# Writing out the remaining loops over batches and groups in a windowed-attention, top-k cross-attention and SwiGLU block

## The chip, the cores and the metric

The kernel runs on one core of one Trainium2 chip. The metric is the time of one execution on the device, in microseconds. A core has five engines with an instruction stream each: TensorE (PE in the profile, its weight loads PEld), VectorE (DVE), ScalarE (ACT), GpSimd (POOL) and SyncE (SP), which issues every transfer of this kernel. They meet through semaphores alone.

## The reference

Input x is 4 batches of 512 rows of 256 channels; a context has 4 batches of 1601 rows. What is computed, for 16 heads of 16 channels:

```python
m = silu(mod) @ w_ada + b_ada            # nine shifts, scales and gates
h = ln(x) * (1 + sc_msa) + sh_msa
x = x + g_msa * self_attn(h)             # rolled by 64, windows of 128 rows
h = ln(x) * (1 + sc_mca) + sh_mca
x = x + g_mca * topk_cross_attn(h, ctx)  # softmax over the 16 largest of 1601 scores
h = ln(x) * (1 + sc_mlp) + sh_mlp
x = x + g_mlp * ((silu(a) * b) @ w_m2 + b_m2)   # a, b = h @ w_m1 + b_m1, 1024 columns each
```

## The kernel before, in words

The program has six stages, each a block with one function for every engine; between two of them all engines meet. The order in an engine's function is the order of its work, and counts on semaphores (`at(count)`) are the waits.

1. **Modulation**: the nine vectors, once.
2. **Projections** (lines 436 to 608), over the 4 batches `b`: TensorE turns the context and the normed rows (`psX`), multiplies them with the weights (`psP`, `psV`); ScalarE adds biases; VectorE and GpSimd split each of the 12 products `j` of a batch into three bf16 parts (`Pt`, lines 350 to 368); SP writes each with three transfers to DRAM (line 376), from two buffers in turn. Line 357 waits until the transfers of product j-2 have landed.
3. **Self-attention** (lines 646 to 873), over 16 groups of 4 units: scores, maxima, shifted scores (`psB`), exponentials (line 789, ScalarE), product with the values (`psO`), and the copy `OL` (line 794) that SP stores.
4. **Query stage** (lines 1316 to 1418), over batches: `divide_vector` (reciprocal, line 424), output projection, residual (lines 400, 404), norm (lines 291 to 308), query projection and its split.
5. **Cross-attention** (lines 884 to 1312), 64 steps, written out already.
6. **MLP** (lines 1464 to 1610), over batches: GpSimd adds the parts of the next batch's attention (`add_parts`, line 1453) after a bias (`add_bias`, lines 127 and 131), VectorE divides, TensorE multiplies (lines 1584 and 393), ScalarE takes silu (line 1561).

In stages 2, 3, 4 and 6 most engines run a hardware loop (`Fori`) whose counter is a register, and the last pass is written out behind it: on PE, DVE and SP three passes in the loop and one behind it in stages 2 and 6 (SP in stages 4 and 6 two in the loop), ACT and POOL in stage 2 all four in the loop. Self-attention has four groups to a pass, three passes in the loop, one behind. In a loop every wait count, every address of a transfer and every slice `xs[:, b]` comes from a register, so register instructions stand before the wait, the transfer or the operation that uses them. The two helpers that decide this:

```python
def batches(eng, body):                      # line 463
    with eng.Fori(0, B - 1) as b:
        body(b, True)
    body(B - 1, False)

def groups(eng, body):                       # line 677
    with eng.Fori(0, NG // NS - 1) as i:
        for k in range(NS):
            body(NS * i + k, k, i, NS)
    for k in range(NS):
        body(NG - NS + k, k, NG // NS - 1, NS - 1 - k)
```

Of the kernel before, what the change touches and what calls it, by code (L numbers as in the profile page):

```python
# [44 lines left out]
def build(nc, x, cond, ctx, w_ada, b_ada, w_qkv, b_qkv, w_so, b_so, w_q, b_q, w_kv, b_kv,  # L45
# [14 lines left out]
    with ExitStack() as top:  # L60
# [375 lines left out]
        with ExitStack() as s:  # L436
# [25 lines left out]

            def batches(eng, body):

                with eng.Fori(0, B - 1) as b:
                    body(b, True)
                body(B - 1, False)

            @block.sync
            def _(sp):  # L470
# [26 lines left out]
            @block.gpsimd  # L497
            def _(pool):
                pool.wait_ge(s_begun, 1)

                nc.gpsimd.memset(vhc[KLAST // 32 * 32:P, :, NK - 1, :], 0.0).then_inc(s_z, 1)
                pool.wait_ge(s_z, at(1))
                with pool.Fori(0, B) as b:
                    norm_pool(pool, t, b)
                    for j in range(J):
                        split_pool(pool, f, b, J, j, width[j], isq[j])
# [28 lines left out]
            @block.scalar  # L535
            def _(act):
                act.wait_ge(s_begun, 1)
                act.wait_ge(s_we, at(64))
                act.wait_ge(s_bs, at(2))
                act.wait_ge(s_z, at(1))  # L540
                with act.Fori(0, B) as b:
                    for j in range(JC):
                        split_scalar(act, f, b, J, j, width[j], bk[:, j % KC:j % KC + 1], 1.0)
                        if j == 0:
                            act.wait_ge(s_vcd, at(16 * b))
                        for kt in beside(j):
                            act.wait_ge(s_v, at(NV * b + kt + 1))
                            nc.scalar.copy(vhc[0:rows[kt], :, kt, :],
                                           head_major(psV[kt % 2][0:rows[kt], 0:C])).then_inc(s_vc, 1)
                        if j == JC - 3:  # L550
                            norm_scalar(act, t, b, 0, s_v, NV)
                    for j in range(JC, J):
                        i = j - JC
                        split_scalar(act, f, b, J, j, L, bqks[:, i:i + 1], QSCALE if isq[j] else 1.0)
                        if j == JC:
                            act.wait_ge(s_vsd, at(16 * b))
                        for m in beside(j):
                            act.wait_ge(s_v, at(NV * b + m + 1))
                            nc.scalar.copy(vhs[:, :, m - NK, :], head_major(psV[m % 2][:, 0:C])).then_inc(s_vc, 1)
# [86 lines left out]
        with ExitStack() as s:  # L646
# [30 lines left out]
            def groups(eng, body):  # L677


                with eng.Fori(0, NG // NS - 1) as i:  # L680
                    for k in range(NS):
                        body(NS * i + k, k, i, NS)
                for k in range(NS):
                    body(NG - NS + k, k, NG // NS - 1, NS - 1 - k)

            @block.sync
            def _(sp):
# [628 lines left out]
        with ExitStack() as s:  # L1316
# [12 lines left out]
            @block.sync  # L1329
            def _(sp):  # L1330
                set_to_one(sp)
                sp.sem_inc(s_begun, 1)
                sp.dma_start(wso[:, :, :], w_so.rearrange("(k p) n -> p k n", p=P)).then_inc(s_w, 16)
                sp.dma_start(brow[0][:, :], row(b_m2).to_broadcast([P, C])).then_inc(s_w, 16)
                sp.dma_start(wq[:, :, :], w_q.rearrange("(k p) n -> p k n", p=P)).then_inc(s_w, 16)
                sp.dma_start(bq[:, :], column(b_q), allow_slow_non_contiguous=True).then_inc(s_w, 16)
                divide_sync(sp, o, 1, os_d)
                with sp.Fori(0, B - 2) as b:
                    divide_sync(sp, o, b + 2, os_d)
                    for j in range(J):  # L1340
                        split_sync(sp, f, b, J, j, L, qc_d, j, 0, True)
                for b in range(B - 2, B):
                    for j in range(J):
                        split_sync(sp, f, b, J, j, L, qc_d, j, 0, True)
                for k in range(2):
                    sp.wait_ge(f["parted"][k], at(16 * PARTS * B * J // 2))

            @block.gpsimd
            def _(pool):
                pool.wait_ge(s_begun, 2)  # L1350
                norm_pool(pool, t, 0)
                with pool.Fori(0, B - 1) as b:
                    for j in range(J):
                        split_pool(pool, f, b, J, j, L, True)
                    norm_pool(pool, t, b + 1)
                    add_bias(pool, gb, b, 1)
                for j in range(J):
                    split_pool(pool, f, B - 1, J, j, L, True)
                pool.wait_ge(t["xnorm"], at(NT * B))
                add_bias(pool, gb, B - 1, 1)  # L1360

            @block.vector
            def _(dve):
# [7 lines left out]
                    norm_vector(dve, t, b, a["added"], NT * b)  # L1371

                residual(0, True)
                with dve.Fori(0, B - 1) as b:
                    for k in range(KC):
                        divide_vector(dve, o, b + 1, k)
                    for j in range(J):
                        split_vector(dve, f, b, J, j, L, True)
                    residual(b + 1, False)
# [3 lines left out]
            @block.scalar  # L1383
            def _(act):
                act.wait_ge(s_begun, 2)
                act.wait_ge(s_bs, at(1))
                norm_scalar(act, t, 0, 1, f["prod"], J)
                with act.Fori(0, B - 1) as b:
                    for j in range(J):
                        split_scalar(act, f, b, J, j, L, bqs[:, j:j + 1], QSCALE)  # L1390
                    norm_scalar(act, t, b + 1, 1, f["prod"], J)
                for j in range(J):
                    split_scalar(act, f, B - 1, J, j, L, bqs[:, j:j + 1], QSCALE)

            @block.tensor
            def _(pe):
# [14 lines left out]

                output(0, True)
                norm_tensor(pe, t, 0)
                with pe.Fori(0, B - 1) as b:
                    queries(b)
                    output(b + 1, False)
                    norm_tensor(pe, t, b + 1)
# [46 lines left out]
        with ExitStack() as s:  # L1464
# [13 lines left out]
            def _(sp):  # L1478
# [13 lines left out]

                for c in range(QUADS):
                    fetch_part(sp, 1, c)
                with sp.Fori(0, B - 2) as b:
                    for c in range(QUADS):
                        fetch_part(sp, b + 2, c)
                    store(b, J * (b + 1) + NT)
# [5 lines left out]
            def _(pool):  # L1504
                pool.wait_ge(s_begun, 3)
                norm_pool(pool, t, 0)
                with pool.Fori(1, B) as b:
                    pool.wait_ge(t["xnorm"], at(NT * b))
                    add_bias(pool, gb, b - 1, 2)
                    add_parts(pool, b)  # L1510
# [5 lines left out]
            def _(dve):  # L1516
# [29 lines left out]

                dve.wait_ge(s_wl, at(64))
                residual(0, 0, True)
                with dve.Fori(0, B - 1) as b:
                    body(b, True)  # L1550
                body(B - 1, False)

# [1 line left out]
            def _(act):  # L1554
# [8 lines left out]

                act.wait_ge(s_wl, at(64))
                norm_scalar(act, t, 0, 2, s_u, HC)
                with act.Fori(0, B - 1) as b:
                    gates(b)
                    norm_scalar(act, t, b + 1, 2, s_u, HC)
                gates(B - 1)
# [2 lines left out]
            def _(pe):  # L1572
# [32 lines left out]
                pe.wait_ge(s_wl, at(64))  # L1605
                output(0, 0, True)
                norm_tensor(pe, t, 0)
                with pe.Fori(0, B - 1) as b:
                    body(b, True)
                body(B - 1, False)  # L1610

# [24 lines left out]
```

## Time and profile before

| | us |
|---|---|
| median of 3 runs | 1801.54 (1795.81 to 1802.66) |
| the profiled execution | 1802.79 |
| its span | 1801.0 |
| projections, from 37 to 275 | 238 |
| self-attention, from 275 to 444 | 169 |
| query stage, from 444 to 562 | 118 |
| cross-attention, from 562 to 1535 | 973 |
| MLP, from 1535 to the end | 266 |

The profiled execution lies 1.25 us above the median, and its span 1.8 us below its own time. Over the span TensorE is busy 78%, VectorE 72%, GpSimd 58% and ScalarE 57%. A share over the whole span says little here, since the stages have different limits. A row of the timeline gives start, duration, engine, line, operation, what is written and read, how many were merged, and in brackets how long the engine stood idle before it and what ended that. L12 is line 12 of the kernel. A "q" behind an engine's name means its sequencer: register operations, waits and transfer issues stand there.

### The profile page before, as it was taken

What the parts mean: (1) busy time and instruction counts of PE and PEld (TensorE: products, weight loads), DVE (VectorE), ACT (ScalarE), POOL (GpSimd) and SP (SyncE); (2) the same over time, 40 slices, a digit from 0 to 9 for tenths busy, and PEclk for the clock granted to TensorE, in tenths of its full rate; (3) what the DMA queues carried; (4) which work ended last, traced back from release to release, by engine and by line L of the source; (5) the groups of instructions that cost most, each with busy time, mean ns of one, the idle gap of its engine ahead of it and who ended that gap; (6) DMA issues with size and microseconds to landing.
All of it is one profiled execution on the core that took longest, in us unless ns stands there. A gap on an engine that the chain in (4) does not pass through costs nothing. (4 is left out here: it accounts for less than half of the span.)

```text
span 1801.0 us, 36070 instructions
## 1 busy us (share of the span) xinstructions
PE 1412.6 (78%) x10454; PEld 786.2 (44%) x10454; DVE 1288.5 (72%) x6089; ACT 1029.3 (57%) x1509; POOL 1043.7 (58%) x1002
## 2 busy tenths in 40 slices
PE   6787755887453888888888888888888888259998
PEld 3454533675321444444444444444444444125555
DVE  2444434444776999999999999999999996325542
ACT  1232220343012899999999999999999997011111
POOL 0122221113133888998989989889989888234400
PEclk8898885999665899999999999999999999669999
DMA  5666675563225122222222222222222221221200
GB/s 165 184 211 212 189 217 109 132 133 96 96 93 157 32 55 54 54 54 55 53 54 54 54 54 54 54 54 55 58 56 55 55 55 67 103 93 61 102 8 16
DMA packets 240641, 158.15 MB, mean 88 GB/s; under 512 B 145591, under 2 KB 206653, under 8 KB 239933
## 3 DMA queue, kind: packets, MB, share of 16 engines
q1 hardware_dynamic: 240446, 155.95, 32.1%
q8 instruction: 73, 1.20, 0.3%
q14 instruction: 122, 1.00, 0.2%
HBM read 85.38 MB, written 70.53 MB: 87 GB/s over the span
## 5 line engine op out<-in xcount | busy, mean ns | idle before, releaser
L1070 DVE MAX8 cand<-S 128x8 f32<-128x101 f32 (+1 forms) x4096 | 761.9, 248 | 12.3 <-DVEq L1130 8.4
L1186 ACT ACTIVATE W<-psB 128x512 f32<-128x512 f32 (+1 forms) x832 | 467.9, 638 | 71.7 <-PE psB L1259 70.2
L1025 POOL TENSOR_SCALAR N<-S,next 128x1601 bf16<-128x1601 f32 x256 | 411.9, 1609 | 42.7 <-DVE next L1091 22.8
L1029 POOL TENSOR_SCALAR N<-N 128x1601 bf16<-128x1601 bf16 x256 | 390.9, 1527 | 49.2 <-POOL N L1025 39.6
L1168 ACT COPY S<-psS 128x1601 f32<-128x1601 f32 x256 | 389.8, 1523 | 42.0 <-PE psS L1234 30.7
L1256 PE MATMUL psB<-Q,K 99*128 99x512 bf16 (+1 forms) x832 | 320.2, 385 | 31.6 <-POOL N L1029 25.6
L1259 PE MATMUL psB<-negbig,N 128*128 128x128 bf16 (+1 forms) x3328 | 323.0, 219 | 0.0
L1234 PE MATMUL psS<-K,Q 96*128 96x512 bf16 (+1 forms) x1024 | 223.3, 341 | 114.0 <-ACT S L1168 96.6
L1259 PEld LDWEIGHTS psB<-negbig,N 128*128 128x128 bf16 (+1 forms) x3328 | 259.7, 99 | 99.5 <-issue 1.1
L1272 PE MATMUL psO<-W,VO 128*32 128x512 f32 x1536 | 205.4, 607 | 0.7 <-ACT W L1186 0.7
L368 POOL TENSOR_TENSOR Pt<-R,Pt 128x512 bf16<-128x512 f32 (+1 forms) x56 | 58.8, 1049 | 205.6 <-DVE Pt L362 205.6
L1234 PEld LDWEIGHTS psS<-K,Q 96*128 96x128 bf16 x1024 | 85.0, 99 | 204.1 <-ACT S L1168 119.6
L1256 PEld LDWEIGHTS psB<-Q,K 99*128 99x128 bf16 (+1 forms) x832 | 81.3, 98 | 190.1 <-issue 102.4
L357 DVE CAST Pt<-T 128x512 bf16<-128x512 f32 (+1 forms) x56 | 24.7, 442 | 113.5 <-DMA kc_d<-Pt 77.5
L424 DVE RECIPROCAL oR<-oL 128x512 f32<-128x512 f32 x16 | 52.9, 3330 | 65.1 <-POOL oL L1453 65.0
L1561 ACT ACTIVATE SA<-psA,bm 128x512 f32<-128x512 f32 x32 | 22.0, 687 | 133.5 <-PE psU L1584 133.4
L1584 PE MATMUL psA<-hT,wm 128*128 128x512 f32 x128 | 66.6, 646 | 26.6 <-DVE uT L1526 24.9
L1097 DVE TENSOR_SCALAR reach<-cand,next 128x129 bf16<-128x129 f32 x256 | 85.0, 332 | 0.1
L322 ACT ACTIVATE hT<-psX,modT 128x512 f32<-128x512 f32 x24 | 17.4, 775 | 115.0 <-PE psX L315 115.0
L836 PE MATMUL psO<-W,VO 128*64 128x128 f32 x512 | 70.7, 283 | 15.6 <-ACT W L789 15.1
L306 POOL TENSOR_SCALAR ve<-mv 128x4 f32<-128x4 f32 x12 | 2.8, 230 | 131.3 <-DVE mv L295 131.3
L347 ACT ACTIVATE T<-psP,bk 128x512 f32<-128x512 f32 (+1 forms) x32 | 19.0, 595 | 96.2 <-DVE R L360 66.6
(121 smaller groups left out, 1905.2 us busy)
## 6 DMA issues: line engine op xcount, KB each, us to landing
K<-kc_d SPq DMA_DIRECT2D x64, 300.2 KB, 3.0
oc_d<-OL SPq DMA_DIRECT2D x256, 64.0 KB
odd<-oc_d SPq DMA_DIRECT2D x24, 512.0 KB, 4.5
kc_d<-Pt SPq DMA_DIRECT2D x24, 384.0 KB, 3.8
vc_d<-vhc SPq DMA_DIRECT2D x4, 1664.0 KB, 7.0
VO<-vc_d SPq DMA_DIRECT2D x64, 104.0 KB, 3.5
cs<-in_ctx_dram SPq DMA_DIRECT2D x4, 1536.0 KB
kc_d<-Pt SPq DMA_DIRECT2D x24, 256.0 KB, 4.1
```

The source lines that it names most:

```text
L836: mm = nc.tensor.matmul(psO[j // 2][0:4 * HD, w * P:(w + 1) * P], VO[y][:, j * NT + w, :], W[:, j % 2, w * P:(w + 1) * P], start=(j % 2 == ...
L1025: nc.gpsimd.tensor_scalar(N[r][w][:, 0:LC], S[r][w][:, 0:LC], -1.0, next8[r][:, w, 7:8], ALU.mult, ALU.add).then_inc(s_half, 1)
L1029: nc.gpsimd.tensor_scalar(N[r][w][:, 0:LC], N[r][w][:, 0:LC], FAR, 0.0, ALU.min, ALU.max).then_inc(s_pick, 1)
L1070: run = nc.vector.max(cand[:, w, 8 * c:8 * c + 8], S[r][w][:, c * RUN:min(LC, (c + 1) * RUN)])
L1097: nc.vector.tensor_scalar(reach[r][:, w, :, 0:THIRD], cand[:, w, :].rearrange("p (a b) -> p a b", a=3), b[:, 7:8], None, ALU.is_ge).then_i ...
L1168: nc.scalar.copy(S[r][w][:, 0:LC], psS[:, 0:LC]).then_inc(s_ev, 1)
L1186: nc.scalar.activation(W[0:rows[kt], slot(k, kt), :], psB[bank(k, j)][0:rows[kt], :], ACT.Exp).then_inc(s_e, 1)
L1234: mm = nc.tensor.matmul(psS[:, c:c + n], Q[k][0:KROWS, w * P:(w + 1) * P], K[k][0:KROWS, c:c + n], start=True, stop=True)
L1256: nc.tensor.matmul(psB[y][0:m, :], K[k % NS][0:CROWS, kt * P:kt * P + m], Q[k % NS][0:CROWS, :], start=True, stop=True)
L1259: mm = nc.tensor.matmul(psB[y][0:m, w * P:(w + 1) * P], N[r][w][:, kt * P:kt * P + m], negbig[:, :], start=False, stop=True, skip_group_ch ...
L1272: mm = nc.tensor.matmul(psO[c:c + 2 * HD, :], VO[k % NS][:, kt, :], W[:, slot(k, kt), :], start=(g == 0), stop=(g == NG - 1), skip_group_c ...
L1584: mm = nc.tensor.matmul(ps[j % 2][:, :], wm1[:, k, c:c + P], t["hT"][:, k, :], start=(k == 0), stop=(k == KC - 1))
```

## The change

Every `Fori` becomes a Python `range`. The counter is a number when the program is built, so each pass has instructions of its own, with counts and addresses as constants. The operations on data, their order on each engine, the waits that they need, buffers and semaphores are the same; register operations and branches of the loops are gone. Cross-attention had no loop.

```diff
 def batches(eng, body):
-    with eng.Fori(0, B - 1) as b:
-        body(b, True)
-    body(B - 1, False)
+    for b in range(B):
+        body(b, b < B - 1)
...
 def groups(eng, body):
-    with eng.Fori(0, NG // NS - 1) as i:
-        for k in range(NS):
-            body(NS * i + k, k, i, NS)
-    for k in range(NS):
-        body(NG - NS + k, k, NG // NS - 1, NS - 1 - k)
+    for g in range(NG):
+        body(g, g % NS, g // NS, min(NS, NG - 1 - g))
...
-                with pool.Fori(0, B) as b:
+                for b in range(B):
                     norm_pool(pool, t, b)
...
-                with act.Fori(0, B) as b:
+                for b in range(B):
                     for j in range(JC):
...
-                with sp.Fori(0, B - 2) as b:
+                for b in range(B - 2):
                     divide_sync(sp, o, b + 2, os_d)
...
-                with dve.Fori(0, B - 1) as b:
+                for b in range(B - 1):
                     for k in range(KC):
                         divide_vector(dve, o, b + 1, k)
...
-                with pool.Fori(1, B) as b:
+                for b in range(1, B):
                     pool.wait_ge(t["xnorm"], at(NT * b))
```

The other loops of the query stage and the MLP (PE, ACT, DVE, SP, POOL) change in the same way.

ScalarE at the start of self-attention, before: the loop's entry, the load of the table that holds the exponential, and the first groups. Register operations show as REGISTER_ALU and ISA.

```order
L680 UNCONDITIONAL_BRANCH
L680 ISA
L788 REGISTER_ALU
L789 ACT_TABLE_LOAD
L789 ACTIVATE W<-psB 128x512
L788 REGISTER_ALU
L789 ACTIVATE W<-psB 128x512
L793 ISA
L794 COPY OL<-psO 64x512
```

The same place now:

```order
L778 UNCONDITIONAL_BRANCH
L785 ACT_TABLE_LOAD
L785 ACTIVATE W<-psB 128x512 x2
L790 COPY OL<-psO 64x512
L785 ACTIVATE W<-psB 128x512 x2
L790 COPY OL<-psO 64x512
```

The table load stood inside the loop body, so it ran with each of the three passes; now it stands once, ahead of all groups. The MLP's silu (line 1561) changes likewise.

GpSimd in the MLP stage, before, one pass of its loop:

```order
L1507 UNCONDITIONAL_BRANCH
L1507 ISA
L125 REGISTER_ALU
L127 ISA
L127 TENSOR_TENSOR gb<-gate,brow 128x256
L129 REGISTER_ALU
L131 ISA
L131 TENSOR_TENSOR xs<-xs,gb 128x1024
L1448 ISA
L1453 TENSOR_TENSOR oU<-oU,odd 128x1024
L1453 TENSOR_TENSOR oL<-oL,odd 128x1024
```

And now, the same operations:

```order
L127 TENSOR_TENSOR gb<-gate,brow 128x256
L131 TENSOR_TENSOR xs<-xs,gb 128x1024
L1449 TENSOR_TENSOR oU<-oU,odd 128x1024
L1449 TENSOR_TENSOR oL<-oL,odd 128x1024
L1449 TENSOR_TENSOR oU<-oU,odd 128x1024
```

The five register operations ahead of the adds are gone, the adds follow in the old order.

SP in the projections, before, the transfers of the first product of a batch in the loop:

```order
L371 ISA
L376 ISA
L376 DMA kc_d<-Pt 128x3x512
L376 ISA
L376 DMA kc_d<-Pt 128x2x512
L376 ISA
L376 DMA kc_d<-Pt 128x512
L371 REGISTER_ALU
```

Now:

```order
L145 DMA cs<-in_ctx_dram 128x12x256
L147 DMA cs<-in_ctx_dram 65x256
L376 DMA kc_d<-Pt 128x3x512
L376 DMA kc_d<-Pt 128x2x512
L376 DMA kc_d<-Pt 128x512
```

Between two transfers nothing is left; each ISA row was the work on an address.

## Rows read from the trace of the kernel before

**Rows 1.** Busy time of PE, PEld, DVE, ACT, POOL by stretch; clock; DMA.

```profile
562.00:1535.00 973.00, 838.32 (x7744) 415.88 (x7744) 915.01 (x5452) 868.88 (x1215) 856.76 (x770) 0.98 0.24 58
1535.00:1801.00 266.00, 199.20 (x616) 117.47 (x608) 102.91 (x156) 32.22 (x44) 69.15 (x38) 0.86 0.18 61
```

**Rows 2.** Timeline of ScalarE, self-attention, groups in the loop: start, us, what.

```profile
333.26 0.58 ACT L794 COPY OL<-psO 64x512 f32<-64x512 f32 x1 [2.69 <-PE psO L836]
341.70 0.58 ACT L794 COPY OL<-psO 64x512 f32<-64x512 f32 x1 [2.69 <-PE psO L836]
342.30 1.28 ACT L789 ACT_TABLE_LOAD   x1
347.02 0.58 ACT L794 COPY OL<-psO 64x512 f32<-64x512 f32 x1 [2.34 <-PE psO L836]
```

**Rows 3.** Timeline of ScalarE, self-attention, groups written out.

```profile
411.42 0.58 ACT L794 COPY OL<-psO 64x512 f32<-64x512 f32 x1 [2.70 <-PE psO L836]
419.90 0.58 ACT L794 COPY OL<-psO 64x512 f32<-64x512 f32 x1 [2.76 <-PE psO L836]
```

**Rows 4.** Line 376 on SP: duration ns min/median/max, first and last start.

```profile
L376 SPq FUSED_REGOPS  x102: 37/37/57, 55.0 to 504.0; - x102
L376 SPq DMA_DIRECT2D kc_d<-Pt x96: 344/373/1710, 55.2 to 251.6; - x96
```

**Rows 5.** Timeline of VectorE, projections: batch 2 (loop), batch 3 (written out).

```profile
183.35 0.43 DVE L357 CAST Pt<-T 128x512 bf16<-128x512 f32 x1 [3.60 <-DMA kc_d<-Pt]
191.12 0.20 DVE L357 CAST Pt<-T 128x65 bf16<-128x65 f32 x1 [2.87 <-DMA kc_d<-Pt]
...
238.35 0.43 DVE L357 CAST Pt<-T 128x512 bf16<-128x512 f32 x1 [4.47 <-DMA kc_d<-Pt]
246.24 0.20 DVE L357 CAST Pt<-T 128x65 bf16<-128x65 f32 x1 [3.58 <-DMA kc_d<-Pt]
```

**Rows 6.** As rows 1: two passes of the loops of projections and of self-attention.

```profile
106.00:221.00 115.00, 86.09 (x299) 56.97 (x299) 50.30 (x113) 28.22 (x62) 27.12 (x28) 0.84 0.68 207
341.00:411.00 70.00, 59.41 (x645) 48.81 (x643) 31.39 (x41) 28.33 (x50) 11.16 (x49) 1.00 0.61 135
```

**Rows 7.** Transfer queues from 106 to 221 us: packets, MB, share of 16 engines.

```profile
q1 hardware_dynamic: 27981, 23.83, 67.6%
```

**Rows 8.** The same from 562 to 1535 us.

```profile
q8 instruction: 62, 1.02, 0.4%
```

**Rows 9.** The same from 232.6 to 234.1 us.

```profile
q8 instruction: 1, 0.02, 5.4%
```

**Rows 10.** Timeline of SP's queue from 232.6 us.

```profile
232.31 2.12 SPq L376 DMA_DIRECT2D kc_d<-Pt  x2
```

**Rows 11.** Timeline of VectorE: residual and norm, query stage (written out).

```profile
459.77 0.42 DVE L400 TENSOR_TENSOR tmp<-psV,gate 128x256 f32<-128x256 f32 x1
464.72 1.38 DVE L299 TENSOR_SCALAR xn<-xs,mv,rs 128x256 f32<-128x256 f32 x4 [1.56 <-POOL rs L308]
```

**Rows 12.** The same in the MLP stage (in the loop).

```profile
1671.06 0.42 DVE L400 TENSOR_TENSOR tmp<-psV,gate 128x256 f32<-128x256 f32 x1
1676.31 1.38 DVE L299 TENSOR_SCALAR xn<-xs,mv,rs 128x256 f32 x4 [1.71 <-POOL rs L308]
```

**Rows 13.** Timeline of GpSimd, MLP stage: bias in the loop.

```profile
1678.05 0.73 POOL L127 TENSOR_TENSOR gb<-gate,brow 128x256 f32<-128x256 f32 x1 [1.89 <-DVE xn L299]
1678.97 2.35 POOL L131 TENSOR_TENSOR xs<-xs,gb 128x1024 f32 x1 [0.19 <-POOL gb L127]
```

**Rows 14.** The same, written out behind the loop.

```profile
1729.48 0.73 POOL L127 TENSOR_TENSOR gb<-gate,brow 128x256 f32<-128x256 f32 x1 [1.73 <-DVE xn L299]
1730.29 2.36 POOL L131 TENSOR_TENSOR xs<-xs,gb 128x1024 f32<-128x1024 f32 x1
```

**Rows 15.** Timeline of TensorE, MLP stage, batch 1.

```profile
1658.95 2.88 PE L1584 MATMUL psA<-hT,wm 128*128 128x512 f32 x4 [2.36 <-DVE uT L1526]
1664.18 1.93 PE L1584 MATMUL psA<-hT,wm 128*128 128x512 f32 x4
```

More of the change, by code:

```diff
@@ L1351, in _ @@
                 norm_pool(pool, t, 0)
-                with pool.Fori(0, B - 1) as b:
+                for b in range(B - 1):
                     for j in range(J):
@@ L1373, in _ @@
                 residual(0, True)
-                with dve.Fori(0, B - 1) as b:
+                for b in range(B - 1):
                     for k in range(KC):
@@ L1387, in _ @@
                 norm_scalar(act, t, 0, 1, f["prod"], J)
-                with act.Fori(0, B - 1) as b:
+                for b in range(B - 1):
                     for j in range(J):
@@ L1413, in _ @@
                 norm_tensor(pe, t, 0)
-                with pe.Fori(0, B - 1) as b:
+                for b in range(B - 1):
                     queries(b)
@@ L1494, in _ @@
                     fetch_part(sp, 1, c)
-                with sp.Fori(0, B - 2) as b:
+                for b in range(B - 2):
                     for c in range(QUADS):
@@ L1548, in _ @@
                 residual(0, 0, True)
-                with dve.Fori(0, B - 1) as b:
+                for b in range(B - 1):
                     body(b, True)
@@ L1565, in _ @@
                 norm_scalar(act, t, 0, 2, s_u, HC)
-                with act.Fori(0, B - 1) as b:
+                for b in range(B - 1):
                     gates(b)
@@ L1607, in _ @@
                 norm_tensor(pe, t, 0)
-                with pe.Fori(0, B - 1) as b:
+                for b in range(B - 1):
                     body(b, True)
```

## The prediction

> **What bounds the kernel now.** I read the share of busy time by stretch first, then the timeline of the engines at the loops, comparing a pass in the loop with the pass written out behind it: the old kernel holds its own control experiment. Rows 1 show two facts. Cross-attention takes 973 of the span's 1801 us, with VectorE busy 915 of them; it had no loop and is not touched. So the change acts on the other 828 us at most. And in the MLP stage no engine is full (PE 199 of 266 us): there a chain through several engines sets the time, in which a register operation of 40 to 60 ns can count. In the projections VectorE waits before line 357 for transfers: two steps of j take 7.77 us in the loop and 7.89 us written out [rows 5], although in the loop SP has a register operation of 37 ns and an address move ahead of each transfer [rows 4]. So there the transfers decide, not their issue.
>
> **Self-attention: the table load.** A pass in the loop begins with a load of 1.28 us on ScalarE. The copies OL follow each other by 8.44 / 2 = 4.22 us inside a pass; across the load it is 347.02 - 341.70 = 5.32 us [rows 2]. The excess is 1.10 us. The load ran three times; the first lies ahead of the stage's work and stays, the other two go: **-2.2 us**. ScalarE is on the path here, since the row before the load is a wait for PE and PE in turn needs W. What is late next: nothing, the period returns to 4.22 us. Against that, a full group written out takes 419.90 - 411.42 = 8.48 us [rows 3], 0.04 us more than in the loop. I can't name the reason, so I take it as found, for 11 groups: **+0.4 us**. The branches back cost nothing visible beyond the load: the pass boundary at 411.42, which has no load behind it, is followed by a normal period.
>
> **Residual and norm.** From the third product with the gate (line 400) to the normed rows (line 299) it takes 464.72 - 459.77 = 4.95 us written out [rows 11] and 1676.31 - 1671.06 = 5.25 us in the loop [rows 12]: 0.30 us, which is the register work at lines 400, 404, 293 and 297. In the query stage VectorE is the chain, three passes: -0.9 us. The bias of GpSimd follows in two operations: the wait before line 127 ends after 1.89 us in the loop and 1.73 us written out, and line 131 starts 0.92 against 0.81 us later [rows 13, 14]. VectorE stands while line 131 runs in the query stage, so the 0.1 us counts there: -0.3 us. Query stage: **-1.2 us**. The registers of line 426, 355 and 356 lie under running operations, and I cost them at nothing; if that cover went, it would be a saving of 0.1 us each, not a loss.
>
> **MLP.** The cycle is residual, norm, bias, add_parts with two rounds of transfers, reciprocal, line 1526, TensorE. TensorE stands 2.36 us for it in batch 1 [rows 15], and batch 2 is built alike. A pass thus shortens by 0.30 + 0.16 + 0.11 us, well below the 2.36 us that could be had before TensorE itself binds. Two passes with the residual's part, three with the bias's: 2 x 0.30 + 3 x 0.27 = **-1.4 us**. The last residual lies beside TensorE's work and gives nothing. SP's two issues in a round lose their register work (37 ns and a move each [rows 4]), but the second transfer lands behind the first; bounds are 0 and twice 0.07 us for each of 4 rounds in the loop, and I take 0, after rows 5. The load of silu's table (line 1561; of the size of that in rows 2) ran in all three passes too, but VectorE waits for its reciprocal anyway, so it is hidden and its removal worth nothing.
>
> **Projections.** The norm stands in the loop three times; of the 0.30 us some 0.2 belong to it (the rest is the residual): **-0.6 us**. SP's registers: 0, by rows 5; the other bound takes 0.07 us for each of the 3 transfers, in 6 splits per buffer and batch, in three batches: -3.8 us.
>
> **What the change adds: instructions to fetch.** In cross-attention PE ran 2 x 7744 = 15,488 matmuls and weight loads [rows 1], and its instruction queue, q8, moved 62 packets [rows 8]: one for some 250. From 106 to 221 us, two passes of the projections' loop, only the data queue moved anything [rows 7]: a body held in the loop is not fetched again. Written out, those two passes hold 598 such instructions and the two of self-attention 1,288 [rows 6]: 2.4 and 5.2 packets. The MLP has 1,224 for four batches [rows 1], so 2.4 for two, and the query stage fewer than one. That is 10 or 11 more packets for PE. Does one cost? At 232.6 us one such packet was moved [rows 9], and SP's two issues from 232.31 us took 2.12 us [rows 10] instead of some 0.9, at a median of 0.37 us for one [rows 4]; the longest, 1.71 us, is one of them. So a packet that meets SP's issue in a crowded queue delays it by 1.3 us. The bounds for 2.4 packets are 0 (none meets an issue, or the queue is full anyway) and 3.1 us. SP issues for less than half of that time, and not every delay reaches VectorE: I take **+1.0 us**. In self-attention and in the MLP an issue has slack or is rare: 0, the cover being the loads ahead by four groups; without it, 1.3 us each. The Trainium skill, "Runtime: NRT & Kernel Launch", section "Instruction fetch mechanics", says that a crossing from one block of instructions to the next costs little and is mostly hidden. By that rule this term would be 0 and the sum 1.0 us lower; rows 9 and 10 speak against it where the queues are full.
>
> **Sum.** -2.2 + 0.4 - 1.2 - 1.4 - 0.6 + 1.0 = -4.0 us. Against the profiled execution: 1802.79 - 4.0 = 1798.8 us. The median shown lies 1.25 us below that execution, so I forecast **1797.5 us** for the median. A measurement of this kernel can tell about 0.5% (9 us) from no change; the forecast is a gain of 0.2%, and no difference by that measure.
>
> **Rivals.**
> 1. *Straight code frees more than the registers* (faster). Three things would come together: SP's issue counts after all (-3.8 us), no packet meets an issue (-1.0), and TensorE's clock stays high. After its wait TensorE ran four matmuls in 2.88 us and, two groups later, in 1.93 us [rows 15]: 0.95 us lost, on two such groups in each of two batches, 3.8 us. The clock's share of the stage is 0.86 [rows 1], so there is room. Total -4.0 - 8.6 = -12.6, or 1788.9 us. For: a shorter wait may keep the clock up. Against: rows 5, and that the wait shrinks by 0.57 of 2.36 us only.
> 2. *Fetching stalls the engines* (slower). If each packet stopped its engine or the path for 1.3 us, PE's 10.5 would cost 13.7 us, and the other four engines, whose code is copied too, half as much again, 6.9 us: an estimate from rows 1, where VectorE, ScalarE and GpSimd ran 7,437 instructions beside PE's 15,488. Without my +1.0 the gain is 5.0, so +15.6, or 1817.1 us. It decides from 14 us of stalls on, that is if nearly every packet of PE lies on the path. Against: cross-attention fetches 62 of them while VectorE is busy 94%, so nothing waits there.
> 3. *The gain is taken back at once.* After the table load goes, another wait (the maxima of the next group, or a transfer of V) ends at the same time, and in the MLP the transfers land when they did. Then only the norms remain, -1 us: 1800.5 us. Against: the normal period of rows 2 is reached inside each pass with the same waits.
>
> That the change does nothing is excluded by the listings: the table load has left the loop.
>
> **How the numbers follow.** Forecast 0.60, rival 1 0.17, rival 2 0.08, rival 3 0.15. Faster by over 0.5% (below 1792.5 us) only by rival 1: 0.17. Slower by over 0.5% (above 1810.5 us) only by rival 2: 0.08. Within: 0.60 + 0.15 = 0.75. The range goes from rival 1's 1789 us up to 1806 us: rival 3's 1800.5 us with the dearer bounds of the packets, 2.1 us more in the projections and 1.3 us each for three elsewhere (+6.0). It leaves out most of rival 2 and a little beyond rival 1.
>
> **What would show it.** One table load in self-attention and one in the MLP; 16 groups with 4.2 us between copies and no 5.3; about ten more packets in PE's instruction queue, some between 106 and 221 us and between 341 and 411 us; an issue of SP longer than 1.2 us where one falls; VectorE's two steps of j still near 7.8 us; TensorE's wait at batches 1 and 2 of the MLP near 1.8 us. Cross-attention should again take 973 us within 1 or 2. I would be wrong if it moved by more, if the steps of j fell below 7.5 us, or if an engine stood without a releaser where its code is new.

## The result, and the profile after

| | before | after |
|---|---|---|
| median of 5 runs, us | 1800.05 (1795.81 to 1802.66) | 1791.73 (1791.27 to 1792.93) |
| ratio | | 0.9956 (0.9941 to 0.9972) |
| the profiled execution's span, us | 1801.0 | 1790.8 |

The changed kernel is 8 us faster, 0.44%. By the bound of 0.5% that the prediction set for no difference it is no difference; the interval excludes zero, and a second comparison on another occasion (below) gave 0.9953. The forecast was a gain of 4 us. The median lies 5.8 us below the 1797.5 us that were forecast; 1.5 us of that are the kernel before, which came out at 1800.05 instead of the 1801.54 us that the forecast started from. It lies 2.8 us above the 1788.9 us of rival 1.

Timeline of ScalarE in self-attention after the change; it answers to [rows 2] and shows the one table load that is left:

```profile
299.61 1.28 ACT L785 ACT_TABLE_LOAD   x1 [48.71 <-PE psB L820]
300.90 1.09 ACT L785 ACTIVATE W<-psB 128x512 f32<-128x512 f32 x2
306.48 0.58 ACT L790 COPY OL<-psO 64x512 f32<-64x512 f32 x1 [4.50 <-PE psO L832]
...
336.22 0.58 ACT L790 COPY OL<-psO 64x512 f32<-64x512 f32 x1 [2.76 <-PE psO L832]
340.38 0.58 ACT L790 COPY OL<-psO 64x512 f32<-64x512 f32 x1 [2.32 <-PE psO L832]
...
436.35 0.58 ACT L790 COPY OL<-psO 64x512 f32<-64x512 f32 x1 [1.63 <-PE psO L832]
```

The step at the old end of a pass is 340.38 - 336.22 = 4.16 us instead of 5.32. The first row says something that the prediction did not: the load stands behind a wait of 48.71 us for TensorE's psB, and the first exponential behind the load.

Share by stretch, for cross-attention and the MLP, then for the two pieces of [rows 6] moved with the work (busy time of PE, PEld, DVE, ACT, POOL with counts; TensorE's granted clock; DMA share; GB/s):

```profile
552.00:1527.00 975.00, 837.98 (x7744) 415.76 (x7744) 917.07 (x5454) 868.90 (x1215) 856.81 (x770) 0.98 0.24 59
1527.00:1790.80 263.80, 195.56 (x615) 116.49 (x608) 100.84 (x156) 29.67 (x42) 69.14 (x38) 0.88 0.18 62
...
106.00:216.00 110.00, 81.76 (x293) 54.01 (x292) 47.95 (x107) 27.67 (x61) 26.80 (x28) 0.88 0.68 213
334.00:404.00 70.00, 60.73 (x666) 50.17 (x664) 32.12 (x41) 25.77 (x48) 12.17 (x52) 1.00 0.59 138
```

Cross-attention has the work and the clock that it had [rows 1]. Its queues, from 554 to 1529 us, and those of the projections from 106 to 216 us, where there was no instruction packet before [rows 7]:

```profile
q8 instruction: 61, 1.00, 0.4%
...
q8 instruction: 2, 0.03, 0.1%
q14 instruction: 4, 0.03, 0.1%
```

Over the whole span q8 moved 83 packets against 73. One of the new ones came at 127 us and met SP. The row gives two issues together, which take some 1.1 us elsewhere:

```profile
127.05 1.74 SPq L376 DMA_DIRECT2D kc_d<-Pt  x2
```

TensorE in the MLP, batch 1, answers to [rows 15]; GpSimd's bias in batch 2 to [rows 13]:

```profile
1649.48 1.98 PE L1580 MATMUL psA<-hT,wm 128*128 128x512 f32 x4 [1.64 <-DVE uT L1522]
1654.66 1.98 PE L1580 MATMUL psA<-hT,wm 128*128 128x512 f32 x4 [1.48 <-DVE uT L1522]
```

```profile
1668.01 0.73 POOL L127 TENSOR_TENSOR gb<-gate,brow 128x256 f32<-128x256 f32 x1 [1.62 <-DVE xn L299]
1668.82 2.35 POOL L131 TENSOR_TENSOR xs<-xs,gb 128x1024 f32<-128x1024 f32 x1
```

The wait shrank from 2.36 to 1.64 us and four matmuls behind it take 1.98 instead of 2.88 us, so TensorE's clock was high for them, as rival 1 had it. It bought nothing: a wait of 1.48 us for VectorE now stands ahead of the next group, where there was none. From batch 2's first reciprocal (1654.97 before and 1645.50 us now) to the next output projection (1667.66 and 1658.20) it takes 12.69 and 12.70 us.

The one large surprise of the pair was the projections. VectorE's first split of batch 0 and its last of batch 3 in the timeline after the change:

```profile
50.20 0.42 DVE L357 CAST Pt<-T 128x512 bf16<-128x512 f32 x1
...
257.29 1.21 DVE L357 CAST Pt<-T 128x512 bf16<-128x512 f32 x1 [0.30 <-DMA qs_d<-Pt]
```

That is 207.1 us. Before it was 211.5, and the forecast had +0.4. The experiments were made for this.

### The profile page after: what moved, and what is told of

It reads as the page before. It is cut to its first block and busy times, and to the rows that moved or that the text cites. A ratio compares the mean times of both kernels' runs of the same rounds, so it can differ in the third digit from the quotient of the medians.

```text
span 1790.8 us, 34498 instructions
## 1 busy us (share of the span) xinstructions
PE 1407.6 (79%) x10454; PEld 784.1 (44%) x10454; DVE 1285.6 (72%) x6089; ACT 1024.3 (57%) x1505; POOL 1043.4 (58%) x1002
## 5 line engine op out<-in xcount | busy, mean ns | idle before, releaser
L1021 POOL TENSOR_SCALAR N<-S,next 128x1601 bf16<-128x1601 f32 x256 | 411.9, 1609 | 42.5 <-DVE next L1087 19.9
L1268 PE MATMUL psO<-W,VO 128*32 128x512 f32 x1536 | 205.3, 607 | 0.7 <-ACT W L1182 0.7
```

The lines of the kernel that those rows point to most:

```text
L1021: nc.gpsimd.tensor_scalar(N[r][w][:, 0:LC], S[r][w][:, 0:LC], -1.0, next8[r][:, w, 7:8], ALU.mult, ALU.add).then_inc(s_half, 1)
L1268: mm = nc.tensor.matmul(psO[c:c + 2 * HD, :], VO[k % NS][:, kt, :], W[:, slot(k, kt), :], start=(g == 0), stop=(g == NG - 1), skip_group_c ...
```

## The experiments

Twelve kernels, in three groups that shared their runs of the kernel before. One ratio is known to 0.1%, 2 us, so the profile of each (one execution) is read as well. All differences in us below are the ratio's, with half the width of its interval.

**First group: each part of the change by itself.** Theory A says that SP's register work ahead of the first transfer lies on the path in the projections, theory B that the 4.4 us by which the two first profiles differ there are scatter.

p_all, the projections alone:

```diff
-                with eng.Fori(0, B - 1) as b:
-                    body(b, True)
-                body(B - 1, False)
+                for b in range(B):
+                    body(b, b < B - 1)
...
-                with pool.Fori(0, B) as b:
+                for b in range(B):
...
-                with act.Fori(0, B) as b:
+                for b in range(B):
```

> Only the projections are written out, on all five engines; self-attention, query stage and MLP keep their loops. Theory A (SP's register work ahead of each split's first transfer counts, 0.15 us on a chain that goes through the transfers): the way from VectorE's first split of batch 0 to its last of batch 3 falls from 211.5 to about 207.5 us, the time by 4 us. Theory B (the 4 us of that stretch are the scatter of transfers from execution to execution, and the prediction's +0.4 stands): the stretch lies within 1.5 us of 211.5 and the time does not fall.

p_sp, the same for SP alone (the helper of line 463 writes out only where the engine is SP):

```diff
+                for b in range(B - 1) if eng in (nc.sync,) else ():
+                    body(b, True)
+                if eng not in (nc.sync,):
+                    with eng.Fori(0, B - 1) as b:
+                        body(b, True)
                 body(B - 1, False)
```

> Only SP's projections are written out; the other engines keep the loop. Theory A: from the end of GpSimd's third part to the first transfer issue it takes 0.09 us in batches 0 to 2 instead of 0.24, the landing follows the third part after 4.9 us instead of 5.07, and 2.5 to 3 of the stretch's 4.4 us are gained (211.5 to about 208.7). Theory B: the issue comes earlier, the landing does not, and the stretch stays at 211.5. Theory C (the norm and the other engines' registers make the gain): the stretch falls by less than 1 us.

sa_all, self-attention alone:

```diff
-                with eng.Fori(0, NG // NS - 1) as i:
...
+                for g in range(NG):
+                    body(g, g % NS, g // NS, min(NS, NG - 1 - g))
```

> Only self-attention is written out, on all engines. By the prediction's term the stage from the first to the last copy OL falls by 2.2 - 0.4 = 1.8 us, a step of 1.1 at each of the two table loads that go. Rival (gain taken back): the step at a load is there and the next group gives it back, less than 0.5 us in all.

q_mlp, every `Fori` of the query stage and the MLP, and no other:

```diff
-                with sp.Fori(0, B - 2) as b:
+                for b in range(0, B - 2):
...
-                with pool.Fori(1, B) as b:
+                for b in range(1, B):
```

> Only the query stage and the MLP are written out. By the prediction: -1.2 us from the first normed rows of the query stage to its end, -1.4 us in the MLP. Rival (the clock of TensorE and the transfer issues count as well): MLP -2.5 us or more. Rival (transfers land when they did): both together under 1 us.

| kernel | ratio to before | us | projections, first to last split |
|---|---|---|---|
| p_all | 0.9988 (0.9978 to 0.9997) | -2.2 ± 1.7 | 202.9 |
| p_sp | 0.9982 (0.9971 to 0.9994) | -3.2 ± 2.1 | 202.2 |
| sa_all | 0.9983 (0.9972 to 0.9994) | -3.0 ± 2.0 | 205.4, in the loop |
| q_mlp | 0.9994 (0.9986 to 1.0003) | -1.1 ± 1.5 | 202.4, in the loop |

Both theories are hit in part. The two kernels whose projections had not been touched ran through them in 205.4 and 202.4 us, as fast as those written out and 6 to 9 us faster than in the first profile. So a single pair of profiles says nothing about the projections. But the time of p_sp did fall. Self-attention did better than its 1.8 us: the steps across the old table loads are 4.16 us, and its first step is 5.9 instead of 4.3.

**Second group: both kernels again, and the complements.** before2 and after2 are copies. p_notsp writes out the projections on all engines but SP. sa_act writes out self-attention on ScalarE alone:

```diff
+                if eng in (nc.scalar,):
+                    for g in range(NG):
+                        body(g, g % NS, g // NS, min(NS, NG - 1 - g))
+                    return
                 with eng.Fori(0, NG // NS - 1) as i:
```

> The kernel before, profiled a second time. Theory D (execution and chip move the transfers, and TensorE's clock dips by chance; the code of the projections counts little): the stretch from VectorE's first split of batch 0 to its last of batch 3, 211.5 us in the first profile, comes out at 202 to 206 us like that of the two kernels whose projections still had the loop (205.4 and 202.4), and its steps from j = 2 to 7 sum to 73 to 74 us instead of 78.7. Theory A (the loop's registers cost 4 us there): 209 us or more.

> The changed kernel, profiled and timed a second time beside the others of this call. Theory D: the stretch is 1.3 to 2 us shorter than in the kernel before on the same chip (0.7 for the norms, 0.2 for each of three turns of the context), the four parts tried alone (2.1, 3.0 and 1.1 us) add up to the whole: 6 us faster, a ratio near 0.9965. Theory A: 8 us or more, and a stretch 4 us shorter.

> The projections are written out on VectorE, GpSimd, ScalarE and TensorE; SP keeps its loop. Theory D: as fast as the projections written out on all engines (norms -0.7, turns of the context -0.6 us, time 1 to 2 us below before), though the first transfer again leaves 0.24 us after the third part. Theory A: 2.5 to 3 of the 4 us are lost again, the time within 1 us of before.

> Only ScalarE's part of self-attention is written out: the two table loads are gone, no other engine's code changes, and TensorE fetches no more than before. By the prediction the table load is all of the gain there: the steps over the two passes' ends fall from 5.32 to 4.2 us, and the stage by 2.2 us; the whole stage written out costs up to 0.4 us more than this. Rival (the other engines' branches and registers bind next): the steps stay above 4.6 us.

| kernel | ratio to before | us | projections, first to last split |
|---|---|---|---|
| before2 | 1.0007 (0.9997 to 1.0016) | +1.3 ± 1.7 | 203.2, in the loop |
| after2 | 0.9953 (0.9939 to 0.9967) | -8.4 ± 2.5 | 197.9 |
| p_notsp | 1.0004 (0.9992 to 1.0015) | +0.7 ± 2.1 | 205.8 |
| sa_act | 1.0004 (0.9993 to 1.0016) | +0.7 ± 2.1 | 202.1, in the loop |

The kernel before, profiled again, takes 203.2 us for what took 211.5. The gain of the whole, 8 us, is confirmed, so theory D's 6 us, the sum of the parts tried alone, is at the edge of its interval. p_notsp speaks for theory A: without SP written out there is no gain that the times can show. Its rows show SP's delay. GpSimd's third part, then SP's first issue, in p_notsp:

```profile
120.21 1.16 POOL L368 TENSOR_TENSOR Pt<-R,Pt 128x512 bf16<-128x512 f32 x1 [1.55 <-DVE Pt L362]
...
121.60 0.37 SPq L376 DMA_DIRECT2D kc_d<-Pt  x1
```

and in the changed kernel:

```profile
120.41 1.16 POOL L368 TENSOR_TENSOR Pt<-R,Pt 128x512 bf16<-128x512 f32 x1 [1.74 <-DVE Pt L362]
...
121.65 9.52 SPq L376 DMA_DIRECT2D kc_d<-Pt  x9
```

The third part ends at 121.37 and 121.57 us, the issue follows after 0.23 and 0.08 us. Over the 36 splits of batches 0 to 2 it is 0.25 against 0.09. [Rows 4] had the reason: a register operation of 37 ns and a move stand between the wait and the issue, and the gaps around them count as well.

sa_act missed its expectation on time. The two steps fell to 4.17 and 4.35 us, as expected, but the first step of the stage is 5.90 us, and the whole stage is 131.1 us against 133.2 in the kernels so far that keep the loop, the first profile apart. Its first copy comes 49.4 us after the last split of the projections, against 47.5 and 48.2 us in the two kernels with ScalarE's loop in this group (before2, p_notsp). The later start takes back most of the 2.1 us, and a time of +0.7 ± 2.1 us fits. Timeline of ScalarE there:

```profile
304.07 0.58 ACT L798 COPY OL<-psO 64x512 f32<-64x512 f32 x1 [4.44 <-PE psO L840]
...
309.98 0.58 ACT L798 COPY OL<-psO 64x512 f32<-64x512 f32 x1 [4.35 <-PE psO L840]
```

**Third group: taking single parts back out of the changed kernel.** a_late keeps everything written out and adds a delay of SP by hand (`late` is 8 in batches 0 to 2 of the projections, else 0):

```diff
-            sp.sem_inc(s_held, 1)
+            for _ in range(1 + late):
+                sp.sem_inc(s_held, 1)
```

> The changed kernel, with eight more semaphore increments on SP between the wait for the third part and the first transfer of each of the 36 splits of batches 0 to 2 (some 0.4 us by the spacing of such instructions in the trace; the loop had 0.15 us there). Theory A (SP's delay lies on the path): a slope of 18 times the delay, since a batch turns each of two buffers six times: +6 to 7 us against the changed kernel, and 0.15 us are then worth 2.7. Theory D (the transfers' own time decides, the issue is covered): under +1.5 us.

a_projloop puts the three loops of the projections back, a_actloop ScalarE's loop of self-attention (below), a_peloop in the same way TensorE's (`nc.tensor`):

```diff
+                if eng is nc.scalar:
+                    with eng.Fori(0, NG // NS - 1) as i:
+                        for k in range(NS):
+                            body(NS * i + k, k, i, NS)
+                    for k in range(NS):
+                        body(NG - NS + k, k, NG // NS - 1, NS - 1 - k)
+                    return
                 for g in range(NG):
```

> The changed kernel with the projections back in their loops on all engines. Theory A: +4 us against the changed kernel. Theory D: +1.3 us. By the two kernels before (SP alone written out 3.2 us faster, all but SP 0.7 us slower, each with 2 us of uncertainty) I now expect 2.5 to 4.5 us, with the whole of it in the stretch from the first to the last split of VectorE.

> The changed kernel with only ScalarE's loop of self-attention back, so that the two table loads return. Theory E (a table load costs 1.0 to 1.1 us as such, and the longer wait of TensorE lowers its clock for a stretch behind one of the loads, 1.56 us more): first to last copy OL 3.3 to 3.6 us longer than the 129.9 of the changed kernel, one of the two steps 6.9 instead of 5.3 us, with a granted clock near 0.76 in it; time +3.5 us. The prediction's term alone: +2.2 us, both steps 5.3.

> The changed kernel with only TensorE's loop of self-attention back: its instruction packets between the third and the eleventh group go, the table loads stay away. If the +0.4 us of the prediction are these packets, the way from the second to the last copy OL falls from 125.5 to 125.2 us, as where ScalarE alone was written out, and one packet fewer meets SP at the stage's end; time 0.3 to 1.2 us below the changed kernel. Rival (TensorE's branch and registers cost more than the packets): 125.9 us or more, and a slower kernel.

| kernel | ratio to before | us against the changed kernel | projections, first to last split |
|---|---|---|---|
| a_late | 0.9977 (0.9967 to 0.9987) | +4.1 ± 2.6 | 211.5 |
| a_projloop | 0.9976 (0.9965 to 0.9986) | +3.9 ± 2.7 | 210.8, in the loop |
| a_actloop | 0.9983 (0.9972 to 0.9993) | +5.1 ± 2.6 | 211.9 |
| a_peloop | 0.9950 (0.9937 to 0.9963) | -0.8 ± 2.9 | 206.9 |

(The changed kernel stands here with 0.99545, the mean of its two comparisons, known to 0.0010.)

SP's delay lies on the path, but not with its full weight. In a_late the first issue follows the third part after 0.63 us, 0.54 more than in the other kernels written out; the landing follows after 5.34 us against 4.92 and 5.02 on the same occasion, and the time rises by 4.1 us. That is 7.6 us of time for one us of delay, less than half of theory A's 18. The loop's 0.15 us is then worth 1.1 us (0.4 to 1.9), and not 2.7, if the price per delay is the same for a small delay as for this one. By the landing the same: 0.15 us of earlier issue made it 0.1 us earlier on average in the comparable pairs. The profile's stretch decides nothing here, since two kernels with the same code in it, a_actloop and a_peloop, are 5 us apart.

a_actloop shows theory E as it was put. Timeline of ScalarE, then share by stretch over the two steps:

```profile
342.25 0.58 ACT L797 COPY OL<-psO 64x512 f32<-64x512 f32 x1 [2.76 <-PE psO L839]
342.85 1.28 ACT L792 ACT_TABLE_LOAD   x1
344.14 1.09 ACT L792 ACTIVATE W<-psB 128x512 f32<-128x512 f32 x2
347.62 0.58 ACT L797 COPY OL<-psO 64x512 f32<-64x512 f32 x1 [2.40 <-PE psO L839]
...
377.41 0.58 ACT L797 COPY OL<-psO 64x512 f32<-64x512 f32 x1 [2.76 <-PE psO L839]
378.01 1.28 ACT L792 ACT_TABLE_LOAD   x1
379.30 1.08 ACT L792 ACTIVATE W<-psB 128x512 f32<-128x512 f32 x2
384.35 0.58 ACT L797 COPY OL<-psO 64x512 f32<-64x512 f32 x1 [3.96 <-PE psO L839]
```

```profile
342.20:349.10 6.90, 4.53 (x52) 3.79 (x52) 2.92 (x5) 4.42 (x7) 0.64 (x3) 1.00 0.63 153
377.00:383.90 6.90, 5.30 (x43) 4.39 (x42) 2.59 (x4) 2.95 (x4) 0.53 (x2) 0.75 0.64 148
```

The first step is 5.37 us at a clock of 1.00, the second 6.94 us at 0.75: the same load, and 1.57 us more where TensorE was set to its lower level of 1.2 GHz for a part of the stretch. The stage from first to last copy is 134.0 us against 129.9. TensorE's first product behind each of the two loads:

```profile
344.88 1.06 PE L839 MATMUL psO<-W,VO 128*64 128x128 f32 x8 [1.30 <-ACT W L792]
380.04 1.55 PE L839 MATMUL psO<-W,VO 128*64 128x128 f32 x8 [1.30 <-ACT W L792]
```

The wait for the exponential was 1.30 us both times, and the clock fell at one of them only. Six of the seven profiles with ScalarE's loop have such a fall at one of the two loads, and none of the seven without it has one there. So the fall comes with the load, but what decides whether it comes is not shown.

a_peloop gives 124.9 us from the second to the last copy against 125.5, so TensorE's code is where the +0.4 us come from (0.6 here). The expectation's cause, the packets, is not. The two copies of one group in the changed kernel, then in a_peloop:

```profile
348.86 0.58 ACT L790 COPY OL<-psO 64x512 f32<-64x512 f32 x1 [2.33 <-PE psO L832]
353.17 0.58 ACT L790 COPY OL<-psO 64x512 f32<-64x512 f32 x1 [2.76 <-PE psO L832]
...
349.32 0.58 ACT L797 COPY OL<-psO 64x512 f32<-64x512 f32 x1 [2.26 <-PE psO L839]
353.57 0.58 ACT L797 COPY OL<-psO 64x512 f32<-64x512 f32 x1 [2.70 <-PE psO L839]
```

The step is 4.31 against 4.25 us, and so it is in every group where TensorE's code is written out or in its loop (two first groups at a lower clock apart), while q8 moved only 9 packets in the stage (4 in a_peloop). A difference that comes back in each group is not made by packets; what makes it stays open. At the stage's end the expected gain did not come (next section). In time the kernel can't be told from the changed one.

## Where the gain came from, over all profiles

The fourteen profiles (both kernels twice, ten others) allow a comparison of every stretch, in the loop against written out, whatever the rest of the kernel. The bounds of a stretch are starts of rows of the kind shown: VectorE's splits (Pt), ScalarE's copies OL, VectorE's normed rows xn.

| stretch | in a loop: mean (range, profiles) | written out | difference |
|---|---|---|---|
| projections, first to last split | 205.9 (202.1 to 211.5, 6) | 205.3 (197.9 to 211.9, 5) | unclear |
| last split to first copy OL | 48.05 (47.5 to 48.6, 7) | 49.08 (48.7 to 49.4, 7) | **+1.0** |
| first to last copy OL | 133.1 (131.8 to 134.0, 7) | 130.2 (129.2 to 131.5, 7) | **-2.9** |
| last copy OL to first xn of the query stage | 21.3 (21.0 to 21.5, 7) | 21.9 (21.4 to 22.8, 7) | **+0.6** |
| query stage, first to fourth xn | 69.10 (68.9 to 69.3, 7) | 67.64 (67.2 to 68.0, 7) | **-1.5** |
| fourth xn to MLP's first reciprocal | 1018.9 (1018.3 to 1019.4, 7) | 1018.9 (1018.0 to 1020.4, 7) | 0.0 |
| first reciprocal to first xn of the MLP | 18.8 (18.5 to 19.9, 7) | 19.2 (18.3 to 19.9, 7) | +0.4 |
| from there to the end | 227.5 (227.0 to 228.5, 7) | 226.0 (224.9 to 226.9, 7) | **-1.5** |

(For the three rows of self-attention "in a loop" is where ScalarE has its loop. The row of the projections leaves out p_sp and p_notsp, which are mixed, and a_late. The ranges of the fourth row touch, and those of the seventh overlap.) Where one occasion holds both forms, the projections are shorter written out by 4.4, 1.0, 4.8 and 1.4 us, but the spread within one form is as large. Part of the scatter is TensorE's clock (last section): with 1.9 us taken off for each slow turn of the context, the four differences are 4.4, 0.0, 2.9 and 2.4 us, an estimate.

## Why the prediction came out as it did

The table loads, the norms and the bias are right in kind, SP's issue and TensorE's clock were costed wrongly, and the size was half of what was measured: -4.0 us against -8.3 by the medians (-7.9 by the ratio) and -8.4 the second time. Put back alone into the changed kernel, the loops of the projections cost 3.9 us and ScalarE's loop of self-attention 5.1 us. Term by term:

- **Table loads, -2.2.** Right for what it counts: both steps fell by 1.15 us. Two things were missed. The price of a load in the loop was read from the one profile of seven in which TensorE's clock did not dip behind one of them; in the six others one of the two steps was 6.9 us. Written out, a dip of 1.6 us came in the first step in two of seven. And "the first lies ahead of the stage's work and stays" is wrong: with the loop the load runs at its entry, here in a_actloop,

```profile
275.72 1.28 ACT L792 ACT_TABLE_LOAD   x1 [18.06 <-SPq L83]
```

  and written out it runs behind the wait for psB (299.61 us in the rows of the result). The first copy comes 1.0 us later for it, by the means of the table. The listing of the change showed load and exponential in the same order in both kernels; the wait between branch and load is a semaphore instruction of its own, and the term was read from a listing without it. The Trainium skill, "ScalarE: Activation LUTs", section "What ACT_TABLE_LOAD costs", gives 1283 ns for the load and about 1380 ns more for a drain at every switch to a different set; the trace agrees on the first (1.28 us in every row) and not on the second, since the exponential starts 1.29 us after the load does, and so it does at 299.61 us, where the load before was the one for the modulation's silu.
- **A full group written out, +0.4.** Right in kind, 0.3 to 0.6 us, and in TensorE's code: 125.54 us with TensorE written out, 125.20 and 124.92 without. Why is open; the packets are excluded above.
- **Query stage, -1.2.** -1.5, right in kind. Each boundary of stages has its own surprise: from the last copy to the first xn it takes 0.6 us more. The last stores of self-attention on SP, in the changed kernel and in a_peloop:

```profile
434.14 5.00 SPq L700 DMA_DIRECT2D os_d<-OL  x4
...
434.18 4.87 SPq L707 DMA_DIRECT2D os_d<-OL  x4
```

  Each holds one issue that takes 1.78 and 1.65 us, with an instruction packet at 437.4 us in both. The 16 matmuls that open the query stage, in the changed kernel and in a_late, where no packet met these stores:

```profile
448.49 6.05 PE L393 MATMUL psV<-wso,oT 128*128 128x256 f32 x16 [12.18 <-DMA bq<-in_L_xcond_b_q_dram]
...
452.75 6.61 PE L394 MATMUL psV<-wso,oT 128*128 128x256 f32 x16 [10.65 <-DMA bq<-in_L_xcond_b_q_dram]
```

  In the three profiles with such an issue (both of the changed kernel, and a_peloop) they start 12.0 to 12.2 us after the last copy, in the other eleven 10.6 to 11.7 us; by the means the met issue costs 1.0 us. The matmuls themselves take 5.15 us (clock 0.70) in the first profile and 5.8 to 6.7 us (0.53 to 0.62) in all others, before2 among them. Three of the seven written out have the met issue, which makes 0.4 of the row's 0.6 us; the rest is within the scatter that the clock makes.
- **MLP, -1.4.** -1.5 from the first xn to the end, right in kind. The +0.4 ahead of it is not shown, since the ranges overlap: it is the first product at a lower clock (16 matmuls at line 393 in 6.47 us, 5.48 in p_all), which before had as well (6.75). TensorE's wait was forecast at 1.8 us and is 1.64. From the output projection to xn a pass takes 8.23 us written out and 8.64 in the loop, in every profile within 0.04: 0.4 us, more than the 0.30 worked out. The rest of a pass scatters: written out, a whole pass is 50.2 to 51.7 us, in the loop 51.3 to 51.7 (one 52.3). q_mlp has a packet that meets SP's issue, two issues in

```profile
1633.51 1.97 SPq L1442 DMA_DIRECT2D odd<-oc_d  x2
```

  and that pass is 51.2 us. But the changed kernel and a_peloop have passes of 51.3 and 51.6 us without a long issue, so what the packet costs there is not shown.
- **Projections, -0.6 + 0 + 1.0.** This is the mis-sized term: +0.4 us in sum, where the stretch became 1.0 to 4.8 us shorter in the four comparisons. The norm is right: from the last split of a batch to the first of the next 6.15, 6.18 and 6.24 us against 6.53, 6.47 and 6.22, 0.65 in all. "SP's registers: 0, by rows 5" is wrong. [Rows 5] compare a batch in the loop with a batch written out, 7.77 and 7.89 us, and the same two steps take 8.13, 7.71 and 7.77 us in the three passes of the loop of that one profile: with such a scatter one pair can't exclude 0.15 us. (a_actloop and a_peloop show two executions of one code in this stretch 5 us apart.) Timed, SP's part was worth 1.1 us (0.4 to 1.9) by its slope, 3.2 us, known to 2.1, by putting it in alone (p_sp), and 2.9 us, known to 2.7, by leaving it out alone (p_notsp against p_all); all lie within the prediction's bounds of 0 and 3.8. The way through the turn of the context, 0.2 us in each of three batches (10.65 against 10.87, or 8.71 against 8.94 where TensorE's clock was higher), was not in the prediction at all. The step of j was to stay at 7.8 us and to be wrong below 7.5: at the places of [rows 5] two steps take 7.78, 7.70 and 8.12 us in batches 1 to 3 of the changed kernel, so this mark could not catch the error.
- **Packets.** Ten more in q8, as forecast, two or more in each of the loops' stretches, with an issue of 1.20 us at 127 us, just what the sign asked, and the one of 1.78 us at the end of self-attention. The +1.0 us for the projections took more packets for more met issues, and that step failed: in the first profile two packets met an issue of line 376 (1.48 and 1.71 us), in the changed kernel one of four did (1.20 us), in its second profile two (1.23 and 1.28 us).
- **Rival 1** had the right side and in two of its three parts the right mechanism: SP's issue, and the clock. The clock counts in self-attention, where it was not looked for, and gives nothing in the MLP, where it was. Its third part, that no packet meets an issue, is wrong as it stands (one did), but no more issues were met than before. That the time came out nearer to its 1788.9 us than to the forecast is therefore in part luck.
- **Rivals 2 and 3** are excluded: where a packet's price shows it is 1.0 us, at the end of self-attention, and the time fell by more than the norms' 1 us. How exactly the sum is made up stays open: the stretches above without the projections give -3.9 us, the projections another 1.0 to 4.8, so 5 to 9 us against the measured 8.3 and 8.4. The parts tried alone give 6.3, known to 3.

By the Trainium skill, "Runtime: NRT & Kernel Launch", section "Instruction fetch mechanics", the crossing between blocks is mostly hidden. In the sum as a whole the runs bear that out: ten more packets, and a gain of 8 us. The 1.0 us of the met issue at the end of self-attention is an exception, and "mostly" leaves room for it.

## What to carry to other kernels

A loop that is written out loses more than its registers: a table load leaves the body, but may land behind the first wait of the straight code; look at what it waits for, and place it by an early use of the function. (That version, worth 1.0 us by an estimate from the rows above, wasn't tried.) A register operation counts where it stands between a wait and the transfer that the wait released, and not where its own duration is long. And an absence of difference between two passes of one profile is worth no more than their scatter: profile the same kernel twice before a term is set to zero by such a pair.

## What the runs showed that was not expected

- TensorE's clock makes steps, not noise. The way from the last context product's split to the first one of x (line 357, j 7 to 8) took either 8.5 to 9.1 or 10.4 to 10.9 us in batches 0 to 2 of every profile, loop or not. Share by stretch of two turns of the changed kernel:

```profile
77.50:88.20 10.70, 8.86 (x25) 5.63 (x26) 4.99 (x12) 0.69 (x1) 0.32 (x1) 0.51 0.58 170
134.40:143.10 8.70, 6.87 (x27) 4.92 (x28) 4.94 (x12) 0.69 (x1) 0.32 (x1) 0.72 0.67 196
```

  The same work at a granted clock of 0.51 and 0.72 is 2.0 us apart. Before both TensorE stood for over 7 us (7.54 and 7.27). An execution has zero to three of the slow turns; at 1.9 us each they are a good part of the scatter.
- One table load of 1.28 us can cost 2.7 us of the stage: 1.1 for itself, and 1.6 where TensorE, which has waited for the exponential, goes on at the lower clock.
- The kernel before takes 203.2 or 211.5 us for the same projections, on two occasions. Its median was 1800.1, 1794.4, 1795.2 and 1799.6 us on the four occasions, the last three on different chips. That is up to 5.7 us between occasions, more than most parts of the gain, so a time is compared only with the kernel before of the same occasion.
